# Batch 0's stacked rows by products with a 0/1 matrix, and a new order of the attention's steps

## What was changed

Batch 0 no longer stores and loads its q and k. Eight steps `st` make the stacked rows with TensorE: a 0/1 matrix (`stamp`, f16, built from the identity by VectorE) picks 32 feature rows of q or k and writes each to the rows where its high or low half belongs, and ScalarE copies the two banks into `qs[0]` and `ks[0]`. The 1.0 that pads `ks` comes from `pads` as a bias. The low halves of batch 0 (`ql`) are made by VectorE instead of GpSimd, and the f32 copy of k goes to a buffer of its own (`v_next`'s). GpSimd no longer sets `qs[0]` and `ks[0]`, but sets `v_diag`, which VectorE did. Each maxima step of batch 0 waits for the stacked rows that it reads alone. `vw` of batch 0 waits for the folded weights, as its place in the order is new. ORDER is new throughout, and holds none of the idle steps: those of the start (`idle:0` to `idle:3`), those between the maxima of batch 0 (`idle:17` to `idle:30`), and `idle:4:16`, `idle:5:16` and `idle:6:12` in the later batches.

```diff
@@ -90,7 +90,7 @@
 
 
 M_KINDS = ("xT", "mT", "ct", "cx", "o", "xa", "O", "rt", "lg", "m", "S", "T")
-R_KINDS = ("s", "q", "v", "cT", "W", "kv", "A", "VW", "idle")
+R_KINDS = ("s", "st", "q", "v", "cT", "W", "kv", "A", "VW", "idle")
 BANKS = {**dict.fromkeys(M_KINDS, ("M", 3)), **dict.fromkeys(R_KINDS, ("R", 2))}
 FREED = {"xT": "xT.l", "ct": "ct.n", "cx": "cx.l", "o": "o.d", "xa": "xa.l", "O": "O.d", "rt": "rt.l", "lg": "lg.l",
          "W": "W.l", "kv": "kv.l", "VW": "VW.l", "T": "T.l", "cT": "cT.l"}
@@ -104,54 +104,52 @@
 
 
 ORDER = """
-idle:0:7 wh:0:0 wh:0:1 xT:0:0 xT.l:0:0 xT:0:1 wh:1:0 xT.l:0:1 idle:1:14 q:0:0 x_in:1:0 cT:0:0 idle:2:8 wh:1:1 cT.l:0:0
-ql:0:0 cT:1:0 wk:0:0 q:0:1 ql:0:1 cT.l:1:0 v:0:0 xT:1:0 xT.l:1:0 wk.l:0:0 store:0:0 wk:1:0 wk.l:1:0 W:0:0 xT:1:1
-wk:2:0 stack:0:0 W.l:0:0 W:1:0 xT.l:1:1 wk.l:2:0 idle:3:14 W.l:1:0 q:1:0 va:0:0 wg:0:0 ql:1:0 kv:0:0 q:1:1 ql:1:1
-kv.l:0:0 v:1:0 m:0:0 kv:1:0 m:0:1 kv.l:1:0 m:0:2 va:1:0 kv:2:0 wo:0:0 m:0:3 m:0:4 kv.l:2:0 m:0:5 A:0:0 A.l:0:0 m:0:6
-m:0:7 idle:17:3 m:0:8 idle:18:3 m:0:9 idle:19:3 m:0:10 idle:20:3 m:0:11 idle:21:3 m:0:12 idle:22:3 m:0:13 idle:23:3
-m:0:14 idle:24:3 m:0:15 idle:25:3 m:0:16 idle:26:3 A.s:0:0 store:1:0 m:0:17 idle:27:3 wo.l:0:0 m:0:18 idle:28:3 kv:3:0
-m:0:19 idle:29:3 m:0:20 kv.l:3:0 idle:30:3 m:0:21 stack:1:0 mT:0:0 x_in:2:0 max:0:0 m:1:0 VW:0:0 VW.l:0:0 VW.s:0:0
-A:1:0 m:1:1 A.l:1:0 s:0:0 s:0:1 wg.l:0:0 m:1:2 s:0:2 xT:2:0 s:0:3 xT.l:2:0 A.s:1:0 m:1:3 VW:1:0 VW.l:1:0 VW.s:1:0
-A:2:0 A.l:2:0 w:0:0 m:1:4 s:0:4 A.s:2:0 xT:2:1 VW:2:0 VW.l:2:0 w:0:1 xT.l:2:1 s:0:5 w:0:2 m:1:5 pv:0:0 VW.s:2:0 s:0:6
...
+xT:0:0 xT.l:0:0 xT:0:1 x_in:1:0 wh:0:0 xT.l:0:1 wh:0:1 wh:1:0 wh:1:1 q:0:0 q:0:1 wk:0:0 ql:0:0 ql:0:1 cT:0:0 cT.l:0:0
+wk.l:0:0 st:0:0 m:0:6 st:0:1 m:0:14 st:0:2 m:0:2 v:0:0 wk:1:0 m:0:7 m:0:15 xT:1:0 xT.l:1:0 st:0:3 m:0:8 st:0:4 m:0:16
+xT:1:1 st:0:5 st:0:6 xT.l:1:1 va:0:0 m:0:0 m:0:3 st:0:7 m:0:9 wk.l:1:0 q:1:0 m:0:17 m:0:10 cT:1:0 m:0:18 W:0:0
+cT.l:1:0 wk:2:0 m:0:4 m:0:11 W.l:0:0 ql:1:0 q:1:1 wk.l:2:0 m:0:19 W:1:0 m:0:12 m:0:20 ql:1:1 kv:0:0 W.l:1:0 m:0:1
+kv.l:0:0 wo:0:0 kv:1:0 m:0:5 kv.l:1:0 v:1:0 m:0:13 A:0:0 kv:2:0 A.l:0:0 wo.l:0:0 store:1:0 m:0:21 x_in:2:0 stack:1:0
+A.s:0:0 kv.l:2:0 kv:3:0 mT:0:0 max:0:0 kv.l:3:0 VW:0:0 VW.l:0:0 VW.s:0:0 A:1:0 A.l:1:0 m:1:0 s:0:0 s:0:1 xT:2:0
+A.s:1:0 m:1:1 s:0:2 VW:1:0 va:1:0 xT.l:2:0 xT:2:1 VW.l:1:0 s:0:3 w:0:0 VW.s:1:0 xT.l:2:1 x_in:3:0 m:1:2 A:2:0 A.l:2:0
+A.s:2:0 s:0:4 m:1:3 m:1:4 s:0:5 w:0:1 m:1:5 s:0:6 VW:2:0 m:1:6 VW.l:2:0 w:0:2 pv:0:0 VW.s:2:0 A:3:0 m:1:7 m:1:8 ct:0:0
+A.l:3:0 wg:0:0 w:0:3 s:0:7 ct.n:0:0 s:0:8 m:1:9 s:0:9 A.s:3:0 m:1:10 s:0:10 m:1:11 VW:3:0 VW.l:3:0 VW.s:3:0 m:1:12
...
 """
 
 
@@ -249,6 +247,7 @@
 
     ident, ident16, causal = keep["ident"], keep["ident16"], keep["causal"]
     x2_all, wg, logits = keep["x2_all"], keep["wg"], keep["logits"]
+    stamp, squares, pads = sb("stamp", [128, 2, 2, 128], F16), sb("squares", [128, 32]), sb("pads", [128, 1])
     power = sb("power", [128, 2 * NQ])
     x_tok = sb("x_tok", [128, NQ, D])
     xT = sb("xT", [128, 2, DC, S], F16)
@@ -333,7 +332,19 @@
     var_done, rstd_done, pool_step, dve_step = sem("var_done"), sem("rstd_done"), sem("pool_step"), sem("dve_step")
     e_exp, e_inv, e_prob, xmax_done, x_shifted = (
         sem("e_exp"), sem("e_inv"), sem("e_prob"), sem("xmax_done"), sem("x_shifted"))
+    stamp_clear, squares_sum, stamp_set, pads_set = (
+        sem("stamp_clear"), sem("squares_sum"), sem("stamp_set"), sem("pads_set"))
     use_of = {piece: n for n, piece in enumerate(PIECES)}
+
+    first_k = v_next[:, :, :].rearrange("p (m t) d -> p m (t d)", m=2)
+
+    def kinds_of(x, hl):
+
+        parts = ((0, 0, 1), (0, 1, 0))[x]
+        at = [m for m in range(3) if parts[m] == hl]
+        step = at[1] - at[0] if len(at) > 1 else 1
+        return stamp[:, x, hl, :].rearrange("p (r e) -> p r e", r=2)[:, :, 0:STACK].rearrange(
+            "p r (d m) -> p r d m", m=3)[:, :, :, at[0]:at[-1] + 1:step], len(at)
 
     def fold_done(eng):
 
@@ -421,9 +432,9 @@
                                  .rearrange("(m p) s -> p m s", p=128), qk[:, hl, :, :]).then_inc(qk_stored, 16)
             elif kind == "stack":
 
-                sp.wait_ge(qk_stored, 32 * b + 32)
+                sp.wait_ge(qk_stored, 32 * b)
                 if b < 2:
-                    sp.wait_ge(stack_set, 2 * b + 2)
+                    sp.wait_ge(stack_set, 2)
                 else:
                     filled(sp, r, "s", b - 2, STAGE - 1)
                 rows = dram["qk"][b * 4 * D:(b + 1) * 4 * D, :].rearrange(
@@ -438,7 +449,7 @@
 
                 freed_slot(sp, g, "mT", b, 0)
                 if b >= 2:
-                    sp.wait_ge(stack_in[b % 2], (b // 2 + 1) * 12 * 16)
+                    sp.wait_ge(stack_in[b % 2], (b + 1) // 2 * 12 * 16)
                 for par in range(2):
                     row = 64 * par + STACK
                     sp.dma_start(qs[b % 2][row:row + 1, :, :], neg_maxT[par * PAIRS:(par + 1) * PAIRS, :]
@@ -469,7 +480,9 @@
                 sp.dma_start(a_x[:, :, :, :].rearrange("p l c n -> p (l c n)"),
                              dram["ax"][b * 128:b * 128 + 128, :]).then_inc(ax_in, 16)
             elif kind == "vw":
-                if b > 0:
+                if b == 0:
+                    fold_done(sp)
+                else:
                     filled(sp, g, "O", b - 1, NQ - 1)
                 sp.dma_start(vw[:, :, :, :].rearrange("p l k n -> p (l k n)"),
                              dram["vw"][b * 128:b * 128 + 128, :]).then_inc(vw_in, 16)
@@ -488,18 +501,21 @@
                         pattern=[[-1, 128]], channel_multiplier=1).then_inc(const_step, 1)
         pool.wait_ge(const_step, 4)
         P.tensor_copy(ident16[:, :], ident[:, :]).then_inc(consts, 1)
-        for i in range(2):
-            P.memset(qs[i][:, :, :], 0.0).then_inc(stack_set, 1)
-            P.memset(ks[i][:, :, :], 1.0).then_inc(stack_set, 1)
-            P.memset(v_aug[:, i, :, :, :], 1.0).then_inc(aug_set, 1)
+        P.memset(stamp[:, :, :, :], 0.0).then_inc(stamp_clear, 1)
+        P.memset(v_aug[:, 0, :, :, :], 1.0).then_inc(aug_set, 1)
+        P.memset(qs[1][:, :, :], 0.0).then_inc(stack_set, 1)
+        P.memset(ks[1][:, :, :], 1.0).then_inc(stack_set, 1)
+        P.memset(v_aug[:, 1, :, :, :], 1.0).then_inc(aug_set, 1)
+        for hl in range(2):
+            P.memset(v_diag[:, hl, :, :, :, :].rearrange("p k b r n -> p (k b r n)"), 0.0).then_inc(diag_set, 1)
         P.memset(power[:, 0:NQ], EPS).then_inc(const_step, 1)
         P.memset(power[:, NQ:], -0.5).then_inc(const_step, 1)
         pool.wait_ge(const_step, 6)
         pool.wait_ge(aug_set, 2)
-        pool.wait_ge(stack_set, 4)
+        pool.wait_ge(stack_set, 2)
 
         for kind, b, n in STEPS:
-            if kind == "ql":
+            if kind == "ql" and b > 0:
 
                 freed_slot(pool, r, "q", b, n)
                 P.tensor_tensor(qk[:, 1, 2 * n:2 * n + 2, :], qf[:, :, :], qk[:, 0, 2 * n:2 * n + 2, :],
@@ -581,16 +597,25 @@
             elif kind == "q":
                 if b == 0 and n == 0:
                     act.wait_ge(bias_done, 2)
-                if n == 0:
-                    positive(act, qk_stored, 32 * b)
+                if n == 0 and b > 0:
+                    positive(act, qk_stored, 32 * b - 32)
                 bank, empty = filled(act, r, kind, b, n)
 
-                positive(act, qlo_done, 2 * b + n)
+                if b > 0:
+                    act.wait_ge(qlo_done, 2 * b + n)
+                whole = first_k if (b, n) == (0, 1) else qf
                 for m in range(2):
-                    for out in (qk[:, 0, 2 * n + m, :], qf[:, m, :]):
+                    for out in (qk[:, 0, 2 * n + m, :], whole[:, m, :]):
                         last = A.activation(out, bank[:, m, :], ACT.Identity, bias=qk_bias[:, n, m:m + 1],
                                             scale=QS / (WS * XS) * (HD ** -0.5 if n == 0 else 1.0))
                 last.then_inc(empty, 1)
+            elif kind == "st":
+
+                bank, empty = filled(act, r, kind, b, n)
+                if n == 0:
+                    act.wait_ge(pads_set, 1)
+                A.activation(qs[0][:, n, :], bank[:, 0, :], ACT.Copy)
+                A.activation(ks[0][:, n, :], bank[:, 1, :], ACT.Identity, bias=pads[:, 0:1]).then_inc(empty, 1)
             elif kind == "v":
                 bank, empty = filled(act, r, kind, b, n)
                 positive(act, v_copied, b)
@@ -705,6 +730,18 @@
                 last = V.bn_aggr(meanvar[:, n // 2 * NQ + t, :], stats[:, n // 2 * NQ + t, :])
             last.then_inc(var_done, 1)
 
+        dve.wait_ge(consts, 1)
+        V.tensor_reduce(squares[:, :], ident[:, :].rearrange("p (j e) -> p e j", e=32), AX.X, ALU.add
+                        ).then_inc(squares_sum, 1)
+        V.tensor_reduce(pads[:, :], ident[:, :].rearrange("p (r e) -> p r e", r=2)[:, :, STACK:], AX.XY, ALU.add
+                        ).then_inc(pads_set, 1)
```

(65 more changed lines are left out.)

18 lines of the change are left out of this document (added).

## The program it belongs to

```python
def _L0_attn_ref(x, Wq, bq, Wk, bk, Wv, bv, Wo, bo):      # b, s, d = 4, 512, 256; h, hd = 16, 16
    q = split_heads(x @ Wq + bq)
    k = split_heads(x @ Wk + bk)
    v = split_heads(x @ Wv + bv)
    scores = jnp.einsum('bhqd,bhkd->bhqk', q, k) / math.sqrt(hd)
    causal = jnp.tril(jnp.ones((s, s), dtype=bool))
    scores = jnp.where(causal[None, None], scores, jnp.asarray(-10000.0, scores.dtype))
    probs = jax.nn.softmax(scores, axis=-1)
    ctx = jnp.einsum('bhqk,bhkd->bhqd', probs, v)
    ctx = ctx.transpose(0, 2, 1, 3).reshape(b, s, d)
    return ctx @ Wo + bo

x = _layernorm(x + _L0_attn_ref(x, ...))
x = _layernorm(x + _L0_xattn_ref(x, ctx_768, ...))
x = _layernorm(x + _L0_ffn_ref(x, ...))
```

## Baseline

| | before |
|---|---|
| median of 3 runs | 725.88 us (724.32 to 728.1) |
| the profiled execution | 724.8 us |
| its span | 723.1 us |
| mean granted TensorE clock | 0.934 |
| TensorE products busy | 609.1 us (84%) |
| VectorE busy | 534.3 us (74%) |
| ScalarE busy | 393.3 us (54%) |
| GpSimd busy | 327.5 us (45%) |
| idle products | 129, at 379 ns median |

### Profiler output for the unedited kernel

One profiled execution on the slowest core, in us unless ns is written; L12 is line 12 of the kernel. 1 busy time (PEld: TensorE's weight loads), 2 busy tenths in 40 slices (PEclk: granted clock), 3 DMA queues, 4 the chain that ended last, 5 costly groups with the idle time before them and its releaser, 6 DMA issues. The chain is left out here.

```text
span 723.1 us, 13495 instructions
## 1 busy us (share of the span) xinstructions
PE 609.1 (84%) x5180; PEld 412.0 (57%) x5180; DVE 534.3 (74%) x972; ACT 393.3 (54%) x587; POOL 327.5 (45%) x360
## 2 busy tenths in 40 slices
...
GB/s 234 211 57 87 117 60 175 146 180 230 2 1 38 102 154 1 59 30 61 1 2 117 1 0 125 242 270 244 276 271 303 260 272 305 247 291 196 56 247 116
DMA packets 74383, 104.66 MB, mean 145 GB/s; under 512 B 5184, under 2 KB 62216, under 8 KB 73296
## 3 DMA queue, kind: packets, MB, share of 16 engines
...
## 5 line engine op out<-in xcount | busy, mean ns | idle before, releaser
L237 DVE TENSOR_REDUCE rowmax<-M 128x1 f32<-128x384 f32 (+3 forms) x176 | 104.7, 636 | 45.4 <-PE M L227 43.6
L210 PE MATMUL HB<-xT,w 128*128 128x256 f16 (+1 forms) x1104 | 107.3, 257 | 0.0
L655 ACT ACTIVATE probs<-R 128x1024 f32<-128x1024 f32 x80 | 80.6, 1027 | 48.5 <-PE R L974 48.3
L1704 PE MATMUL YB<-w,h 128*128 128x256 f16 x936 | 105.9, 273 | 0.1
L210 PEld LDWEIGHTS HB<-xT,w 128*128 128x128 f16 x1104 | 94.9, 98 | 9.9 <-DVE xT L1557 0.6
L1704 PEld LDWEIGHTS YB<-w,h 128*128 128x128 f16 x936 | 91.5, 98 | 10.7 <-issue 0.4
L1400 ACT ACTIVATE hf<-HB,b 128x256 f32<-128x256 f32 (+1 forms) x184 | 70.4, 444 | 44.9 <-PE HB L210 41.4
L526 POOL TENSOR_SCALAR_AFFINE_SELECT probs<-probs 128x256 f32<-128x256 f32 x128 | 49.8, 411 | 92.7 <-ACT probs L655 92.2
L1296 POOL DMA_INDIRECT xg<-scratch_xs,src x39 | 77.2, 1980 | 26.2 <-issue 11.0
...
L1569 DVE SCALAR_TENSOR_TENSOR w<-w2f,w 128x2048 f16<-128x2048 f32 x23 | 52.6, 2285 | 9.2 <-ACT w L1386 8.2
L1584 DVE SCALAR_TENSOR_TENSOR h<-hf,h 128x512 f16<-128x512 f32 (+1 forms) x92 | 56.3, 612 | 3.2
...
## 6 DMA issues: line engine op xcount, KB each, us to landing
...
```

What stands on the lines that cost most here:

```text
L210: last = nc.tensor.matmul(out, left(a, k), right(b, k), start=(k == 0 and m == 0), stop=(k == n - 1 and m == 2))
L237: return nc.vector.tensor_reduce(rowmax[:, t, par * PAIRS + p0:par * PAIRS + p0 + pairs], bank[:, 0:pairs * wide].rearrange("p (n w) -> p ...
L655: A.activation(probs[:, n % RING, :, :], bank[:, :, :], ACT.Exp, scale=1.0 / (QS * QS)).then_inc(empty, 1)
L1704: last = M.matmul(YB[q][:, t, :], h[:, q, a, m, t * 128:t * 128 + 128], w2[:, q, b, m, :], start=((m, a, b) == (0, 0, 0)), stop=((m, a) == ...
```

## Expected

The prediction took the round trip as the wait and VectorE's 49 us as the floor for the first score. Its terms: 725.9 - 23 (earlier first score) - 6 (idle products) + 3 (clock) = 700 us, range 685 to 716 us.

## Measured

The edit saved 1.1% of the run time.

| | before | after |
|---|---|---|
| median of 4 runs | 726.99 us (724.32 to 728.3) | 719.0 us (716.36 to 719.43) |
| span of the profiled execution | 723.1 us | 717.7 us |
| first maxima product (TensorE) | 46.4 us | 24.2 us |
| first score product | 101.0 us | 92.4 us |
| end of the attention block (first store of its result) | 435.4 us | 427.6 us |

The ratio after to before is 0.9887, with a 95% interval of 0.9848 to 0.9927: the kernel is faster by 8 us or 1.1%. The forecast was 700 us, and its range of 685 to 716 us does not hold the measured time.

The account below looks back on a forecast made before the run.

Parts of the forecast that it names:

- The first maxima product moves to about 22 us: Setup, batch 0: without the round trip the first maxima product starts near 22 us, not 46.36; 16 ScalarE copies of about 0.6 us.
- The kernel waits on the round trip before: Setup, batch 0: q/k rows stored at 26.67 us, loads issued until 39.3; the kernel waits on this trip through memory.
- VectorE's work bounds the setup, and at 85% use the first score comes 23 us earlier: From 20 us to first score: 49 us of VectorE work, floor about 69 us, at 85% use near 78 us.
- The clock may fall with no idle products; 3 us: Thin stretches of TensorE work: without idle products the granted clock may fall, a loss taken as 3 us.
- Leaving out 32 idle products of the attention stage gives 6 us: From 101 to 380 us: 32 idle products cost at most 12 us; half, 6 us, gained as some filled waits.
- The expert stage moves earlier unchanged: From about 434 us on: the expert stage starts earlier and is otherwise unchanged.
- A slower kernel of about 733 us: Clock at 1.2 GHz through much of setup and a tenth of attention, doubling some 30 us each; slower, chance 0.04.

## Review

### Why the prediction was wrong

The direction was right and the size was not: 700 us forecast, 719.0 us measured, 8 us gained where 26 were expected. The main cause: **the rows came 22.1 us earlier (first maxima product at 24.2 us, before 46.4), but the setup then became TensorE's (busy 61.9 of the 72.4 us from 20 us to the first score, at a granted clock of 0.81), and 13.5 of the 22.1 us were given back before the first score product; and leaving out the idle products gave nothing.** With 19 idle products put back in the setup, the clock of that stretch rose to 0.95, the first score product started at 86.0 us in place of 92.4, and the kernel took 711.8 us; with 44 more in the later batches, it took 708.0 us. In four executions of the new order the stretch took 72.4, 70.3, 69.7 and 66.0 us at clocks of 0.81, 0.85, 0.90 and 0.95, with VectorE's work the same (45.2 to 45.7 us).

- **The first maxima product moves to about 22 us.** Right in kind: measured 24.2 us. The eight steps that make the rows with the 0/1 matrix each cost 1.28 us of ScalarE (two copies of 0.60 and 0.68 us), where 0.6 us a copy was forecast.
- **The kernel waits on the round trip before.** Only half true. TensorE had no wait for those rows in the profile before; it was doing batch 1's work, and the order had been built around the transfer. With the 0/1 products in the old order the kernel took 747.6 us, against 726.3 of the kernel before. The gain belongs to the pair of products and order: with store and load in the new order TensorE waited 26.67 us for the rows, and the kernel took 737.7 us.
- **VectorE's work bounds the setup, and at 85% use the first score comes 23 us earlier.** This is the step that failed, and most of the miss. The work itself was well judged (45.7 us measured from 20 us to the first score, 49 forecast), but VectorE was busy 45.7 of 72.4 us, 63%, and gained 8.6 us. TensorE was the fuller engine: busy 61.9 of the 72.4 us. The trace of the kernel before could have told most of it. From 20 to 101 us TensorE was busy 65.1 us, of which the groups of idle products take 17.8, so 47 us are its own; the groups of 0/1 products add 10 us as measured in after (three of the eight steps at the lower clock), and 57 us of TensorE then stand against 46 us of VectorE, or the 49 us forecast. An estimate from this: 57 us at the same 85% use are 67 us, a first score at 87 us, where the kernel with its clock at 0.95 had it at 86.0 us. The forecast called TensorE's time there "in good part idle products" (they are 13 of its 36.7 us from 46 to 94 us) and did not count the rest.
- **The clock may fall with no idle products; 3 us.** The mechanism was right, the term too small. In the setup alone the clock's share is 6.4 us by the kernel with 19 idle products put back (first score at 86.0 us), and 3.5 us when the two kernels with these products (86.0 and 89.7 us) are set against the two without (92.4 and 90.3 us). It fell behind waits of TensorE of 3.3 us (at 17.8 us) and 4.1 us (at 82.8 us), and once among the short waits of the maxima near 50 us. The Trainium skill, page "TensorE: Matmul & The Clock Gate", section "What's actually happening", has the lower of two levels as the default, which activity lifts; the trace agrees in part: with 8 idle products in the first of those waits the clock stood at 1.00 from 20 to 23.1 us, where after had 0.62 from 20 to 24.2 us, but it fell all the same soon after, and read 0.66 from 23.1 to 33 us.
- **Leaving out 32 idle products of the attention stage gives 6 us.** It gave nothing: from the first score to the end of the attention block 334.4 us before, 335.2 after. The forecast halved a cost of 32 x 0.379 = 12 us, and this cost was mis-sized. 379 ns is one product from its start to its end; in a group they overlap, and each group of 16 took 3.63 us in the kernel before (the two lines below). So the 32 took 7.3 us, and these stood in a wait for batch 2's and 3's stacked rows: after shows TensorE waiting 9.1 us at those two places, and with the products back it waited 2.2 us and the stretch took 333.6 us. A TensorE busy 250.12 of 279 us looked like a bound, but part of this busy time was filler in the very place of a wait.
- **The expert stage moves earlier unchanged.** It does, though the profiled execution of after spent 290.1 us in it and that of before 287.7; the profiled executions of all eight kernels measured lie between 287.0 and 290.1 us.
- **A slower kernel of about 733 us.** It did not come, and the number does not follow from its terms: 30 us of products doubled would add 30 us to the 697 us without the clock's term, which is 727 us, and 30 us in each of the two stages would make 757 us.

```profile
171.62 3.63 PE L885 MATMUL R<-ident 128*128 128x512 f16 x16 [0.91 <-ACT probs L655]
...
251.82 3.63 PE L885 MATMUL R<-ident 128*128 128x512 f16 x16 [0.79 <-ACT v_next L597]
```

In spans, the sum reads: first score -8.6, attention behind it +0.8, expert block +2.4, in all -5.4 us (723.1 to 717.7); the medians differ by 8.0 us.

What stays open: with the clock up, 86.0 us is still 8 us behind the 78 forecast. TensorE was then busy 57.0 of 66.0 us, of which idle products take 2.7, so most of the rest is its own work and the fixed order; no kernel here tells these two apart. The kernel before loses 10.6 us without its idle products, and behind the first score it loses 3.5, 3.3, 0.1 and 3.7 us in the four parts cut at the loads of the maxima, with a clock lower by 0.02 to 0.10 in each. Why the changed kernel, which has no idle products either and waits as long for the same rows, loses under 1 us there is open. So is whether the 44 idle products of the later batches give anything: with them alone the kernel took 712.8 us against 719.0, but its trace puts only 1.6 us into the stretch that they stand in.
